# Taking the filler products of TensorE out of the two full layer norms of a vision tower

**Profile.** How to read it: one execution, slowest core, us unless ns; L and a number is a source line. 1 busy time by engine, 2 the same in 40 slices (tenths; PEclk the granted TensorE clock), 3 DMA queues, 4 the chain that set the end, 5 groups by cost and what they waited for, 6 DMA issues and landing times. The chain is left out here.

```text
span 341.4 us, 4982 instructions; the slowest of 8 cores (333.6 to 341.4 us)
## 1 busy us (share of the span) xinstructions
PE 283.8 (83%) x1818; PEld 202.1 (59%) x1818; DVE 238.6 (70%) x401; ACT 158.4 (46%) x317; POOL 110.1 (32%) x81
## 2 busy tenths in 40 slices
PE   8894969799698967948666577997999789899997
PEld 7463749688566733613322237676889467777665
DVE  0874999692434999999999985483635495559651
ACT  2856995700147395835455441643253244443210
POOL 1000000000023999989999902620120270000000
PEclk9997889989996799998999999997699999999999
DMA  6775780000006995684995000000000000000000
GB/s 150 187 59 142 191 207 29 26 28 6 2 0 102 261 279 107 147 187 113 181 244 133 0 0 0 2 19 11 0 3 0 0 13 18 1 0 2 0 0 26
DMA packets 19799, 24.56 MB, mean 72 GB/s; under 512 B 6615, under 2 KB 16494, under 8 KB 19648
## 3 DMA queue, kind: packets, MB, share of 16 engines
q1 hardware_dynamic: 19776, 24.25, 31.1%
HBM read 23.44 MB, written 0.33 MB: 70 GB/s over the span
## 5 line engine op out<-in xcount | busy, mean ns | idle before, releaser
L1226 POOL TENSOR_TENSOR mb_bu<-mb_du,mb_b_row 128x864 f32<-128x864 f32 x31 | 62.5, 2039 | 2.0 <-DVE mb_hs L1275 1.1
L1043 PE MATMUL mb_ps_y<-mb_prod,ident 128*128 128x512 f32 (+1 forms) x88 | 39.1, 568 | 25.7 <-DVE mb_prod L1283 25.7
L1043 PEld LDWEIGHTS mb_ps_y<-mb_prod,ident 128*128 128x128 f32 x88 | 15.5, 195 | 47.9 <-DVE mb_prod L1283 36.7
L1275 DVE TENSOR_TENSOR_SCAN mb_hs<-mb_hs,mb_bu 128x864 f32<-128x864 f32 x21 | 40.9, 1947 | 0.0
L431 PE MATMUL tok_ring<-tok_wts,tok_stem_pt 120*32 120x432 f32 (+1 forms) x240 | 38.3, 602 | 0.4 <-DVE tok_wts L667 0.3
L432 PE MATMUL tok_ring<-tok_wts,tok_stem_pt 120*32 120x144 f32 (+1 forms) x240 | 36.4, 314 | 0.0
L798 POOL TENSOR_TENSOR R<-R,mb_x 96x576 f32<-96x576 f32 x1 | 1.4, 1397 | 92.6 <-ACT mb_x L778 92.6
L432 PEld LDWEIGHTS tok_ring<-tok_wts,tok_stem_pt 120*32 120x32 f32 (+1 forms) x240 | 28.8, 121 | 4.1
L1156 ACT ACTIVATE mb_hs<-mb_free,mb_a_neg 128x288 f32<-128x288 f32 x48 | 20.1, 472 | 21.7 <-DVE mb_prod L1283 18.7
L667 DVE TENSOR_TENSOR tok_wts<-tok_wts,tok_coords_b 120x2880 f32<-120x2880 f32 (+3 forms) x12 | 25.9, 2158 | 0.4
L1156 ACT ACTIVATE mb_hs<-mb_delta,mb_a_neg 128x288 f32<-128x288 f32 x45 | 20.2, 490 | 12.9 <-DVE mb_prod L1283 10.6
(11 more groups left out here) (407 smaller groups left out, 592.8 us busy)
## 6 DMA issues: line engine op xcount, KB each, us to landing
mb_b_row<-bc_scratch SPq DMA_DIRECT2D x32, 144.0 KB, 5.8
mb_c_row<-bc_scratch SPq DMA_DIRECT2D x32, 144.0 KB, 5.4
tok_coords_b<-offset_scratch SPq DMA_DIRECT2D x7, 540.0 KB, 10.2
w_exp_w<-in_e_w SPq DMA_DIRECT2D x6, 384.0 KB
tok_w_dcn<-in_dcn_w SPq DMA_DIRECT2D x1, 1152.0 KB, 9.1
w_mlp_w<-in_ffn_w SPq DMA_DIRECT2D x2, 576.0 KB
tok_patches<-in_patches SPq DMA_DIRECT2D x6, 168.0 KB, 4.3
w_inp_w<-in_in_w SPq DMA_DIRECT2D x1, 576.0 KB
```

Of the source, the lines that this page charges most:

```text
L1043: last = pe.matmul(ps_y[:, at_cols], ident[:], flat(x)[:, at_cols], start=n == 0, stop=n == UNITS - 1)
L1226: pool.tensor_tensor(bu[n % RING][:], du[d][:], b_row[n % ROW_RING][:].unsqueeze(1).to_broadcast([P, DT, TOK]), ALU.mult).then_inc(bu_done, 1)
L1275: dve.tensor_tensor_scan(o, a, x, 0.0, ALU.mult, ALU.add).then_inc(scan_done, 1)
```

**Starting point.**

- time, median of 3 runs: 339.9 us (338.62 to 341.1)
- the profiled execution's own time: 342.71 us
- span of its slowest core (core 3): 341.4 us
- spans of the eight cores: 333.6 to 341.4 us
- mean granted TensorE clock of the cores: 0.939 to 0.964

**Computes.**

```python
h = tok(x)                              # [64, 36, 192]: stem, offsets, deformable convolution
h = h + mamba(_layernorm(h))            # inside: norm with norm_w, norm_b; x + 0.5*(fwd + bwd)
h = h + routed_ffn(_layernorm(h))       # inside: _ln with g1, b1; scores, q, k, v, merge; _ln; MLP
h = h + rotary_attention(_layernorm(h))
h = h + experts(_layernorm(h))

def _layernorm(x, eps=1e-05):
    return (x - mean(x)) / sqrt(var(x) + eps)     # over the 192 channels
```

**Change tried.** The wait list, which is empty at both calls, and the 12 products ahead of the transposes are taken out of TensorE's program in `layer_norm`. TensorE now waits for the three normalised tiles straight away. All other fillers stay.

```diff
         @run_on(nc.tensor)
         def _(pe):
 
-            wait_all(pe, after[TILES - 1] if isinstance(after, dict) else after)
-            warm_up(pe, ps_t[0], ident, 12)
             pe.wait_ge(normed, TILES)
             for h in range(2):
                 for t in range(TILES):
```

**Effect.** Change in run time: +1.7%.

Without the fillers the kernel takes 346.55 us (median of 4 executions, 344.02 to 347.51), against 339.86 us with them. The ratio is 1.0171, with a 95% interval of 1.0109 to 1.0234. It is slower in both, in the second only just; its size is not settled to better than that.

What follows compares the result with a forecast made beforehand. At two stage starts everything waits for a chain of barrier, statistics, normalised tiles, transposes and first products, with TensorE on the path from the transposes. 339.9 us plus 2 us per norm gave 343.9; predicted 343.6 us, range 340.2 to 347.5.

Steps and rivals of the forecast that it cites:

- Both norms lose the clock from about the first transposes on, for some 4 to 6 us: At both full norms, TensorE idle near 5 us would bring half clock for 4 to 6 us.
- The fillers hold nothing up and free at most a tenth of a microsecond: Ahead of both norms' transposes, fillers end before the last normalised tile; removal frees at most about 0.1 us.
- 2 us at the mamba norm: At the first full norm, half clock would stretch the transposes and input products, taken as 2 us.
- The prediction's strongest counter-argument: First norm's stop only moves a drop due near 105 us; second recovers within its first products; time stays 340.5 us.
- 2 us at the routed block's norm: At the second full norm, half clock would stretch the transposes and query and key products, taken as 2 us.
- the eight products that were counted: Query and key products behind the second norm's transposes; eight at half clock add about 2 us.
- that case, at 3 us more: A low clock stretch lasting to the convolution or the scores would cost 3 us more.
- The sum, 4 us, and 343.6 us: Whole kernel: 2 us at each norm added to 339.9 us gives 343.9 us; 343.6 us was predicted.

Runs made afterwards that it cites:

- second profile of the changed kernel: The changed kernel, without fillers at either norm, profiled once more with no further edit, beside the experiments on one chip; ratio 1.0060 (1.0001 to 1.0120) to the kernel before.
- second set of executions: The changed kernel and three versions with fillers put back, run together on one chip beside 31 executions of the kernel before; changed kernel 1.0060 (1.0001 to 1.0120).

**Why the time came out inside the range, and which steps were wrong.**

The main cause: without the fillers at the second full norm, the routed block's, TensorE stands idle for 4.76 us ahead of that norm's transposes. Its clock then falls to half for some 7 to 10 us, and the key, score and query products, behind which the routed block's value products come, take 7.7 us instead of 5.0. Together with the transposes (0.5 us) and the stretch up to the merge (0.7 us) that is near 4 us in the mean of the cores; from this norm's statistics to the merge every core took 29.7 to 30.3 us, against 25.8 to 27.0 before. With the fillers put back there alone the kernel took 0.9997 times its old time (0.9953 to 1.0041); put back at the first norm, the Mamba block's, alone, 1.0105 times (1.0069 to 1.0141).

Point by point:

- *Both norms lose the clock from about the first transposes on, for some 4 to 6 us.* Right but for the length. In both profiles of the kernel without fillers the granted clock fell to half at both norms on all eight cores, as on core 2, where it was 0.50 in 210 to 214 us behind the 4.76 us stop. It stayed there for 6.8 or 10.2 us, and at the first norm it fell 2 to 3 us ahead of the transposes on eight of the 16 cores. The Trainium skill ("TensorE: Matmul & The Clock Gate", section "What's actually happening") puts it as "the default state is throttled, and activity releases the throttle". This case agrees at the two norms. It doesn't at 101 to 111 us of the kernel before, where the clock fell with TensorE at work, for 7.36 of the 7.90 us ahead of the fall on core 4.
- *The fillers hold nothing up and free at most a tenth of a microsecond.* Wrong for the kernel, right for three of the eight cores, of which the one that was read is one. On the other five the clock was already low when the first norm's fillers ran; the transposes waited for them, 1.4 us on core 1. The mean from statistics to transposes went from 3.81 to 2.91 us.
- *2 us at the mamba norm.* The step that failed. The products there did stretch, by 3.1 us with their transposes, but from the first norm's statistics to the second's the kernel took 120.9 us with the fillers and 120.3 and 121.5 us without. The fillers' own 0.9 us came back, and the half clock that every core had at 101 to 111 us was gone, which gave back 1.1 to 1.2 us ahead of the first scan; the scan itself was 0.7 to 1.6 us shorter. With the first norm's fillers alone put back, the half clock at 101 to 111 us was back on all eight cores, and both stretches had their old length (10.56 and 93.91 us). The prediction's strongest counter-argument, a drop of the clock that is moved rather than added, is what happened at this norm.
- *2 us at the routed block's norm.* Too small. It is 3.9 us up to the merge (0.49 + 2.67 + 0.71), because the low clock outlasted the eight products that were counted and reached the four score products and, on some cores, some of the last eight. The prediction named that case, at 3 us more, and left it out of its sum. Part of the loss can come back: in the second profile of the changed kernel three cores had a stretch of half clock of at most 3.4 us, or none, at 230 to 245 us and took 99.7 us from the merge to the last expert output product, the other five, with 6.8 us of it, 101.8 to 102.0; in the first profile all eight had 6.8 us of it.
- *The sum, 4 us, and 343.6 us.* The measured 346.55 us lies in the range, but the sum was put together wrongly: 0 and 4 in place of 2 and 2. That the two errors cancel is luck: only by it is the sum's 4 us near the 3 to 4 us that the cores lost on average. (The working gives 343.9 us; the 0.3 us between that and 343.6 is not worked out.) The rest of the 6.7 us is not accounted for in full. In the profiled execution the slowest core had one more stretch of half clock, at 293 us, which put it 1.3 us behind the next core; in a second profile no core had it. In a second set of executions the change cost 0.6% and not 1.7%: the median before was 341.2 us in place of 339.86, and the slowest core of the changed kernel lay 2.9 us above the mean of its cores in place of 4.0. Why the sets differ stays open.

**What to carry to other kernels.**

Work that keeps TensorE's clock up has to be judged by what the stretch behind it decides, norm by norm: at one norm the 12 products were worth 3 to 4 us, at the other nothing, with a stop of 4.8 or 5.2 us and 6.8 or 10.2 us of half clock at either. Before such products are priced from one core's trace, look at all cores: where the clock is low already, the fillers take longer (4.50 us in place of 2.83 on one core here) and delay what they were to speed up. And when a change adds a stretch of half clock, look for one that has gone elsewhere before adding its cost to the sum.

**What the runs showed of the hardware that was not expected.**

The clock fell at the start of the scan with TensorE busy. On core 4 of the kernel before TensorE worked for 7.36 us of the 7.90 ahead of the fall, at full clock, and then ran at half for 10.3 us (windows as above: busy by engine, PEclk, DMA):

```profile
95.00:102.90 7.90, 7.36 (x30) 4.83 (x29) 2.22 (x6) 4.87 (x12) 0.00 (x0) 1.00 0.07 6
102.90:113.20 10.30, 9.32 (x24) 6.78 (x23) 8.23 (x12) 5.53 (x13) 8.17 (x6) 0.50 0.71 125
```

Without the first norm's fillers the same part of the program kept the clock at 1.00 from 101 to 111 us, on all 30 cores that the means use in four profiles; with them the clock fell there on all 16 cores of two profiles. So the products that run there do not by themselves decide whether the clock holds. What else does was not tried.

Six fillers in place of twelve at the second norm, with no stop over 1.7 us, kept the clock on two cores of eight. Half of the fillers was thus worth neither all nor nothing: it depended on the core.
